# Masks signed and merged two units ahead, W2 kept with ones, factors B split once

## The chip, the cores and the metric

One core of a Trainium2 chip runs the whole program. Times are device microseconds of one execution; the kernel before has 816.58 us (median of three runs, 813.87 to 817.21).

## The reference

Eight sequences of 256 tokens with 1024 features go through four residual layers, x = x + layer(x), in float32:

```python
x = x + einsum('bsi,boi->bso', x, w0[ids0])                                  # layer 0: a matrix per batch
x = x + x @ W1.T + b1 + ((x @ A1[id]) @ B1[id]) * 2.0                         # layer 1: shared matrix, rank 16
x = x + x @ W2.T + b2 + einsum('bsi,bio->bso', x, 2 * mask - 1) * coeff[b]    # layer 2: a mask per batch
x = x + x @ W3.T + b3 + (x @ A3[id].T) @ B3[id].T                             # layer 3: shared matrix, rank 16
```

The masks are int32, 1024 x 1024 for each batch.

## The kernel before

The batches form two groups of four, and a group goes through the four layers in turn (layers 0 to 3 of group 0, then of group 1); features lie on partitions, and all activations stay in SBUF. Every float32 operand is split into a high and a low half in TensorE's fast float32 format (fp32r), and a product is three matmuls: high x high, high x low, low x high (L971, L972, L973). ScalarE's copy makes a high half (L448), VectorE's subtraction the low half (L688 for weights, L755, L777, L804 for activations).

Weights come in units of 128 output columns by 1024 inputs, 512 KB. Layers 0 and 2 have 32 units per group, two (the two batches of a pair) for each of 16 output tiles; a unit is 24 matmuls of 256 columns. Layers 1 and 3 work on a pair of 512 columns with a seven-product scheme (A11, A12, S1 to S4, A22; 14 units), with sums of weight blocks made on VectorE (L705 to L720) in group 0 alone. Group 0 writes the split units to HBM and group 1 reads them back.

A unit lands in one of RAW = 6 slots (SyncE's queue, `load_unit`, L292; a slot is free when the unit six before is multiplied). Its high half goes to one of HI = 4 slots, its low half overwrites the raw slot. In layer 2 the raw mask is first signed in place by ScalarE (`sign`, L477: 2 x mask - 1), then VectorE's `merge` (L735) multiplies it by the batch's coefficient and adds the W2 tile from one of two `aux` slots (GpSimd's queue loads the 8 W2 tiles twice per group, L391). The engines' orders are written out by hand. In layer 2 ScalarE's `own_layer` runs copy of unit i, then sign of i + 1; VectorE's runs low half of i, then merge of i + 1. At each tile VectorE's `drain` adds the PSUM bank (and in layer 2 the bias) to the running value `val` (L745, L747); the result is split by `result_hi` and `result_lo` for the next layer.

In `shared` (layers 1 and 3) ScalarE begins each sum (L445: bank plus bias into `val`), VectorE's `finish_sum` adds the second bank (L814); after layer 1 `sum_hi` and `sum_lo` (L777) split it, one sum at a time. The low-rank part multiplies by A (L1031), splits the result (`product_hi`, `product_lo`, L835) and multiplies by B (L1038). Factor B of each of the four batches is loaded in eight copies of its 16 rows, 512 KB, and split by two ScalarE instructions and one VectorE instruction per batch (L825) at tiles 10 to 13 of the layer before.

## Time and profile before

| | us |
|---|---|
| median of three runs | 816.58 |
| profiled execution | 814.71 |
| its span, first to last instruction | 812.9 |
| TensorE, VectorE, ScalarE busy | 743.9, 559.4, 412.2 |
| mean granted clock of TensorE | 0.985 |

Busy times of different engines overlap; matmul ends are modelled, so a busy TensorE is not one at its peak.

### The profile page before, as it was taken

The numbers are of one execution on the slowest core, as the hardware profiler recorded it, in microseconds if no ns is written. First come the engines' busy times: TensorE is split into PE (matmuls) and PEld (weight loads), VectorE is DVE, ScalarE is ACT, GpSimd is POOL, SyncE is SP. The second block draws the span as 40 slices with busy tenths as digits, with TensorE's granted clock in tenths as the row PEclk, the third lists the DMA queues.
The fourth block names the chain that finished last, engine by engine and source line by source line (L and its number), as shares of the span: only waits on it lengthen the run. The fifth ranks groups of instructions, "written<-read, shape, count | busy, mean of one in ns | idle before, by whom it ended". The sixth has DMA issues, their size and how long they took to land.

```text
span 812.9 us, 11983 instructions
## 1 busy us (share of the span) xinstructions
PE 743.9 (92%) x4800; PEld 675.0 (83%) x4800; DVE 559.4 (69%) x613; ACT 412.2 (51%) x498; POOL 75.4 (9%) x145
## 2 busy tenths in 40 slices
PE   2999999999788878899999999999979888899995
PEld 2999988788788877778899999888868887788884
DVE  3867879757788898887637775660478888968012
ACT  4646744544566686626325574442345666834210
POOL 1000021130000001122430000000000000001012
PEclk9999999999899999989999999999989999999999
DMA  8685595695587656769999756445446877464542
GB/s 319 227 299 182 182 361 207 233 359 185 157 311 252 226 197 234 276 217 386 388 372 354 254 181 235 156 156 206 140 146 196 334 232 216 160 236 151 206 147 104
DMA packets 59098, 190.67 MB, mean 235 GB/s; under 512 B 6802, under 2 KB 12946, under 8 KB 59042
## 3 DMA queue, kind: packets, MB, share of 16 engines
q1 hardware_dynamic: 41218, 128.99, 46.2%
q0 software_dynamic: 16672, 58.81, 19.7%
q10 hardware_dynamic: 1152, 2.10, 0.8%
q8 instruction: 38, 0.62, 0.3%
q14 instruction: 18, 0.15, 0.1%
HBM read 152.13 MB, written 37.75 MB: 234 GB/s over the span
## 4 chain that ended last, share of the span: by engine, by line
PE 43%; DVE 24%; issue 12%; ACT 11%; DMA 6%; SPq 2%; POOL 1%; POOLq 0%; DVEq 0%; ACTq 0%
PE bank L971 14%; PE bank L972 13%; PE bank L973 13%; DVE w_lo_f L735 10%; ACT w_hi L448 9%; DVE w_lo L688 4%; DMA w_lo_f<-w_dram 3%; DVE val L814 2%; PE bank L1031 2%; DMA kept_lo<-w_lo 2%; DVE act_f L799 2%; ACT act L448 1%; DVE act L804 1%; DVE lora_b L825 1%; PE bank L1038 1%
## 5 line engine op out<-in xcount | busy, mean ns | idle before, releaser
L971 PE MATMUL bank<-act,w_hi 128*128 128x256 f32 (+1 forms) x1472 | 474.9, 323 | 56.4 <-DVE w_lo L688 54.9
L972 PE MATMUL bank<-act,w_hi 128*128 128x256 f32 (+1 forms) x1472 | 468.3, 318 | 0.0
L973 PE MATMUL bank<-act,w_lo 128*128 128x256 f32 (+1 forms) x1472 | 467.5, 318 | 0.0
L971 PEld LDWEIGHTS bank<-act,w_hi 128*128 128x128 f32 x1472 | 283.8, 193 | 86.0 <-DVE w_lo L688 41.7
L973 PEld LDWEIGHTS bank<-act,w_lo 128*128 128x128 f32 x1472 | 283.9, 193 | 17.9
L972 PEld LDWEIGHTS bank<-act,w_hi 128*128 128x128 f32 x1472 | 284.1, 193 | 16.1
L688 DVE TENSOR_TENSOR w_lo<-w_lo_f,w_hi 128x1024 fp32r<-128x1024 f32 x148 | 180.9, 1223 | 91.9 <-ACT w_hi L448 91.8
L448 ACT ACTIVATE w_hi<-w_lo_f 128x1024 fp32r<-128x1024 f32 x148 | 156.0, 1055 | 162.6 <-DVE w_lo_f L735 62.5
L448 ACT ACTIVATE act<-val 128x512 fp32r<-128x512 f32 x112 | 69.5, 623 | 69.2 <-DVE val L814 40.7
L735 DVE SCALAR_TENSOR_TENSOR w_lo_f<-w_lo_f,coeff_sb,aux 128x1024 f32<-128x1024 f32 x64 | 81.9, 1280 | 29.1 <-ACT w_lo_f L477 27.2
L814 DVE TENSOR_TENSOR val<-bank,val 128x512 f32<-128x512 f32 x64 | 42.3, 685 | 55.2 <-PE bank L1038 55.2
L445 ACT ACTIVATE val<-bank,bias 128x512 f32<-128x512 f32 x64 | 41.9, 682 | 66.7 <-PE bank L973 66.7
L477 ACT ACTIVATE w_lo_f<-w_lo_f 128x1024 f32<-128x1024 int32 x64 | 66.7, 1043 | 4.6 <-DMA w_lo_f<-mask_dram 4.6
L391 POOL DMA_DIRECT2D aux<-w_dram x32 | 16.9, 529 | 373.7 <-DVE w_lo_f L735 365.7
L755 DVE TENSOR_TENSOR act<-val,act 128x512 fp32r<-128x512 f32 x64 | 43.9, 686 | 4.2 <-ACT act L448 4.2
L448 ACT ACTIVATE act<-act_f 128x1024 fp32r<-128x1024 f32 (+1 forms) x48 | 41.1, 906 | 6.6 <-DVE act_f L799 5.7
L777 DVE TENSOR_TENSOR act<-val,act 128x512 fp32r<-128x512 f32 x32 | 21.9, 692 | 23.9 <-ACT act L448 23.9
L804 DVE TENSOR_TENSOR act<-act_f,act 128x1024 fp32r<-128x1024 f32 x32 | 37.7, 1219 | 0.0
L381 POOL DMA_DIRECT2D kept_hi<-w_hi x28 | 14.9, 533 | 207.7 <-DVE w_lo L688 207.7
L448 ACT ACTIVATE w_hi<-aux 128x1024 fp32r<-128x1024 f32 x8 | 8.5, 1061 | 42.1 <-DVE aux L715 28.6
L400 POOL DMA_DIRECT2D out_dram<-val x32 | 17.3, 541 | 134.8 <-DVE val L814 133.9
L1031 PE MATMUL bank<-act,lora_a 128*32 128x256 f32 x256 | 29.7, 276 | 0.0
(35 smaller groups left out, 319.2 us busy)
## 6 DMA issues: line engine op xcount, KB each, us to landing
w_lo_f<-w_dram SPq DMA_DIRECT2D x92, 512.0 KB, 4.5
w_lo_f<-mask_dram SPq DMA_DIRECT2D x64, 512.0 KB, 4.1
aux<-w_dram POOLq DMA_DIRECT2D x32, 512.0 KB, 4.5
kept_hi<-w_hi POOLq DMA_DIRECT2D x28, 512.0 KB, 5.6
kept_lo<-w_lo POOLq DMA_DIRECT2D x28, 512.0 KB, 6.7
w_lo<-kept_lo SPq DMA_DIRECT2D x28, 512.0 KB, 4.5
w_hi<-kept_hi SPq DMA_DIRECT2D x28, 512.0 KB, 3.5
lora_b_f<-lb_dram SPq DMA_DIRECT2D x16, 512.0 KB, 4.4
```

The lines of the kernel that those rows point to most:

```text
L445: return nc.scalar.activation(dst, src, ACT.Identity, bias=b)
L448: return nc.scalar.activation(dst, src, ACT.Copy, scale=scale)
L477: nc.scalar.activation(raw_slot(u), raw_slot(u).bitcast(I32), ACT.Copy, scale=2.0, bias=-1.0).then_inc(sign_ready, 1)
L688: tt(lo_slot(u), src, hi_slot(u).bitcast(F32), ALU.subtract).then_inc(split_ready, 1)
L735: nc.vector.scalar_tensor_tensor(raw_slot(u), raw_slot(u), coeff_sb[:, batch:batch + 1], aux_slot(w % AUX), ALU.mult, ALU.add).then_inc(me ...
L755: tt(part(s, o % HT, 1), by_batch(val_tile(o, j)), part(s, o % HT, 0).bitcast(F32), ALU.subtract).then_inc(own_split, 1)
L804: tt(parts(s, 2 * i, 1), f32_pair(s, 2 * i), parts(s, 2 * i, 0).bitcast(F32), ALU.subtract).then_inc(t_split, 1)
L814: tt(v, (b if (half, j) in ((1, 1), (1, 2)) else a)[m][:, :], v, ALU.add).then_inc(sum_done, 1)
L971: nc.tensor.matmul(dst, lhs_hi, moving_hi, start=start, stop=False, skip_group_check=more)
L972: nc.tensor.matmul(dst, lhs_hi, moving_lo, start=False, stop=False, skip_group_check=more)
L973: return nc.tensor.matmul(dst, lhs_lo, moving_hi, start=False, stop=stop, skip_group_check=more)
L1031: last = nc.tensor.matmul(dst[0:ROWS, b * TOKENS:(b + 1) * TOKENS], a, part(s, k % HT, h)[:, b, :], start=(k == 0 and h == 0), stop=(k == ...
```

## The change

RAW becomes 7. In layer 2 ScalarE signs unit i + 2 after the copy of i, with the coefficient folded in (Identity with a per-partition scale of 2 x coeff and bias of -coeff), and VectorE merges i + 2 after the low half of i, by a plain add of W2. The layer's drain goes to ScalarE (`masked_drain`: bank plus bias into `val`); in place of adding the old value, ones are added to the diagonal blocks of W2 once, in layer 0 of group 0: GpSimd's queue loads each W2 tile, VectorE adds ones to 128 columns (`plus_one`), the tile is written to HBM (`kept_w2`) and read from there afterwards. Factor B is loaded once per batch into 16 partitions, all four batches are split by one ScalarE and one VectorE instruction, and SyncE copies the halves into place, 32 copies of 64 KB within SBUF per layer, 8 behind each of the last four unit loads of the layer before. In the shared layers a weight sum is made ahead of the previous unit's low half (`weights_ahead`), `finish_sum` of a tile comes before the split of the one before (`finish_and_split`), and signs and merges 0 to 4 of the masked layer lie between them.

```diff
-RAW, HI, AUX = 6, 4, 2
+RAW, HI, AUX = 7, 4, 2
+AHEAD = 2
+COPIES = STACK
+W2_AT = [1 + 3 * o // 2 for o in range(OT)]
...
# SyncE
-                    sp.dma_start(lora_b_raw[:, b * D:(b + 1) * D], pick(b_table, rows[b])).then_inc(
+                    sp.dma_start(lora_b_raw[b * RANK:(b + 1) * RANK, 0:D], pick(b_table, rows[b])).then_inc(
                         lora_loaded, 16)
+            def copy_lora(g, layer, b):
+                sp.wait_ge(lora_b_split, shared_layer(g, layer) + 1)
+                for h in range(2):
+                    src = lora_h[h * QUAD * RANK + b * RANK:h * QUAD * RANK + (b + 1) * RANK, :].bitcast(F32)
+                    for c in range(COPIES):
+                        at = (h * COPIES + c) * RANK
+                        sp.dma_start(lora_b[at:at + RANK, b * D:(b + 1) * D].bitcast(F32), src).then_inc(
+                            lora_b_ready, 16)
...
+                    if i >= OWN - QUAD:
+                        copy_lora(g, 1, i - (OWN - QUAD))
...
# GpSimd
-                pool.dma_start(aux_slot(w % AUX), w2[o, :, :]).then_inc(w2_loaded[w % AUX], 16)
+                pool.dma_start(aux_slot(w % AUX), kept_w2[o, :, :]).then_inc(w2_loaded[w % AUX], 16)
+            def keep_w2(o):
+                pool.wait_ge(w2_plus, o + 1)
+                pool.dma_start(kept_w2[o, :, :], aux_slot(o % AUX)).then_inc(w2_kept[o % AUX], 16)
+            def load_plain_w2(o):
+                if o >= AUX:
+                    pool.wait_ge(w2_kept[o % AUX], 16 * (o // AUX))
+                pool.dma_start(aux_slot(o % AUX), w2[o, :, :]).then_inc(w2_loaded[o % AUX], 16)
             def store(g, c, i):
...
+            pool.wait_ge(units_done, 1)
+            for o in range(AUX):
+                load_plain_w2(o)
+            for o in range(OT):
+                keep_w2(o)
+                if o + AUX < OT:
+                    load_plain_w2(o + AUX)
             for i in range(PRODUCTS):
                 if i == AT["A22", 1]:
+                    for s in range(AUX):
+                        pool.wait_ge(w2_kept[s], 16 * (OT // AUX))
                     for w in range(AUX):
                         load_w2(0, w)
                 spill(1, i)
...
# ScalarE
-                nc.scalar.activation(raw_slot(u), raw_slot(u).bitcast(I32), ACT.Copy,
-                                     scale=2.0, bias=-1.0).then_inc(sign_ready, 1)
+                j, b = 1 - i // (OWN // 2), i % PAIR
+                at = QUAD * g + PAIR * j + b
+                nc.scalar.activation(raw_slot(u), raw_slot(u).bitcast(I32), ACT.Identity,
+                                     scale=coeff_two[:, at:at + 1],
+                                     bias=coeff_neg[:, at:at + 1]).then_inc(sign_ready, 1)
...
+            def masked_drain(g, t):
+                j, o = 1 - t // OT, t % OT
+                act_e.wait_ge(units_done, unit(g, 2, 2 * t + 1) + 1)
+                identity(val_tile(o, j), own_bank(2, t)[:, :],
+                         bias[:, OT + o:OT + o + 1]).then_inc(own_drained, 1)
...
+            def lora_b_part(g, layer):
+                copy(lora_h[0:P // 2, :], lora_b_raw[0:P // 2, 0:D], LORA_SCALE[layer]).then_inc(lora_b_hi, 1)
...
+                        if layer == 2 and i + AHEAD < OWN:
+                            sign(g, i + AHEAD)
...
# VectorE
                 dve.wait_ge(sign_ready, OWN * g + i + 1)
-                dve.wait_ge(w2_loaded[w % AUX], 16 * (OT * g + w // AUX + 1))
-                nc.vector.scalar_tensor_tensor(
-                    raw_slot(u), raw_slot(u), coeff_sb[:, batch:batch + 1],
-                    aux_slot(w % AUX), ALU.mult, ALU.add).then_inc(merged, 1)
...
+                dve.wait_ge(w2_loaded[w % AUX], 16 * (OT // AUX + OT * g + w // AUX + 1))
+                tt(raw_slot(u), raw_slot(u), aux_slot(w % AUX), ALU.add).then_inc(merged, 1)
+            def plus_one(o):
+                dve.wait_ge(w2_loaded[o % AUX], 16 * (o // AUX + 1))
+                ap = aux_slot(o % AUX)[:, o * P:(o + 1) * P]
+                tt(ap, ap, one[:, :], ALU.add).then_inc(w2_plus, 1)
...
+            def weights_ahead(layer, n):
+                if n + 1 < PRODUCTS:
+                    shared_sum(layer, n + 1)
+                shared_weight(layer, n)
...
                             own_weight(g, layer, i)
-                            if layer == 2 and i + 1 < OWN:
-                                merge(g, i + 1)
+                            if i == OWN - 1 and g == 0:
+                                shared_sum(layer + 1, 0)
+                        if layer == 2 and i + AHEAD < OWN:
+                            merge(g, i + AHEAD)
                         if i == 2 * t + HI - 1 and t:
                             result_lo(g, layer, t - 1)
...
+            def finish_and_split(g, layer, first, last):
+                for n in range(first, last):
+                    finish_sum(g, layer, n)
+                    if layer == 1 and n > first:
+                        sum_lo(g, n - 1)
...
# end of a shared layer
-                for n in range(HT, 2 * HT):
-                    finish_sum(g, layer, n)
-                    if layer == 1:
-                        sum_lo(g, n)
-                if layer == 1:
-                    merge(g, 1)
+                finish_and_split(g, layer, HT, 2 * HT)
                 if next_group:
                     for t in range(OT, OT + HT):
                         next_lo(t)
                 next_weights(g, layer, 11)
-                for n in range(2 * HT, 3 * HT):
-                    finish_sum(g, layer, n)
-                    if layer == 1:
-                        sum_lo(g, n)
+                if layer == 1:
+                    sum_lo(g, 2 * HT - 1)
+                    merge(g, 1)
+                finish_and_split(g, layer, 2 * HT, 3 * HT)
+                next_weights(g, layer, 12)
                 if layer == 1:
                     merge(g, 2)
-                next_weights(g, layer, 12)
+                    sum_lo(g, 3 * HT - 1)
+                    merge(g, 3)
+                finish_sum(g, layer, 3 * HT)
+                next_weights(g, layer, 13)
                 if layer == 1:
-                    merge(g, 3)
-                for n in range(3 * HT, 3 * HT + 2):
-                    finish_sum(g, layer, n)
-                    if layer == 1:
-                        sum_lo(g, n)
-                next_weights(g, layer, 13)
-                for n in range(3 * HT + 2, 4 * HT):
-                    finish_sum(g, layer, n)
-                    if layer == 1:
-                        sum_lo(g, n)
+                    merge(g, 4)
+                    sum_lo(g, 3 * HT)
...
```

## Rows read from the trace of the kernel before

**Rows 1.** Page, parts 1 and 5: busy us (share); group, busy and mean ns, idle before.
```profile
PE 743.9 (92%) x4800; PEld 675.0 (83%) x4800; DVE 559.4 (69%) x613; ACT 412.2 (51%) x498; POOL 75.4 (9%) x145
...
L445 ACT ACTIVATE val<-bank,bias 128x512 f32<-128x512 f32 x64 | 41.9, 682 | 66.7 <-PE bank L973 66.7
```

**Rows 2.** Windows, one per layer: us, busy us by engine, clock, DMA share, GB/s.
```profile
14.30:108.93 94.63, 93.99 (x768) 93.75 (x769) 71.01 (x81) 56.28 (x66) 2.13 (x5) 1.00 0.69 238
108.93:197.20 88.27, 87.90 (x434) 73.56 (x433) 66.86 (x76) 42.12 (x56) 14.24 (x27) 1.00 0.74 275
197.20:318.79 121.59, 101.86 (x771) 96.00 (x769) 104.05 (x106) 79.88 (x89) 6.88 (x13) 0.97 0.67 221
318.79:413.20 94.41, 90.15 (x432) 75.56 (x433) 72.21 (x84) 43.76 (x58) 29.35 (x55) 0.96 0.88 318
413.20:506.72 93.52, 92.70 (x771) 92.30 (x770) 61.82 (x69) 49.30 (x57) 3.74 (x7) 1.00 0.76 275
506.72:594.20 87.48, 87.48 (x435) 73.74 (x434) 40.76 (x48) 31.17 (x43) 0.53 (x1) 1.00 0.48 169
594.20:716.98 122.78, 102.18 (x771) 96.33 (x770) 104.59 (x106) 80.66 (x90) 6.87 (x13) 0.97 0.66 221
716.98:804.60 87.62, 87.62 (x434) 73.70 (x432) 32.05 (x37) 21.71 (x29) 8.11 (x15) 1.00 0.49 171
```

**Rows 3.** Waits of TensorE: total us, times, longest.
```profile
PE bank L971 <- DVE w_lo L688: 54.9, 61, 14.3
PE bank L1038 <- DVE lora_h L835: 4.3, 1, 4.3
```

**Rows 4.** Timeline of ScalarE in group 1's masked layer: start, us, instruction, idle before.
```profile
643.88 1.06 ACT L448 ACTIVATE w_hi<-w_lo_f 128x1024 fp32r<-128x1024 f32 x1 [1.54 <-DVE w_lo_f L735]
644.84 1.04 ACT L477 ACTIVATE w_lo_f<-w_lo_f 128x1024 f32<-128x1024 int32 x1
645.79 0.61 ACT L448 ACTIVATE act<-val 128x512 fp32r<-128x512 f32 x1
647.43 1.06 ACT L448 ACTIVATE w_hi<-w_lo_f 128x1024 fp32r<-128x1024 f32 x1 [1.02 <-DVE w_lo_f L735]
```

**Rows 5.** Timeline of VectorE in the same stretch.
```profile
642.56 1.28 DVE L735 SCALAR_TENSOR_TENSOR w_lo_f<-w_lo_f,coeff_sb,aux 128x1024 f32<-128x1024 f32 x1
...
644.97 1.23 DVE L688 TENSOR_TENSOR w_lo<-w_lo_f,w_hi 128x1024 fp32r<-128x1024 f32 x1 [0.47 <-ACT w_hi L448]
646.12 1.28 DVE L735 SCALAR_TENSOR_TENSOR w_lo_f<-w_lo_f,coeff_sb,aux 128x1024 f32<-128x1024 f32 x1
```

**Rows 6.** Timeline of VectorE at the end of layer 1, groups 0 and 1.
```profile
178.66 0.69 DVE L814 TENSOR_TENSOR val<-bank,val 128x512 f32<-128x512 f32 x1
...
576.01 1.28 DVE L735 SCALAR_TENSOR_TENSOR w_lo_f<-w_lo_f,coeff_sb,aux 128x1024 f32<-128x1024 f32 x1 [26.18 <-ACT w_lo_f L477]
...
589.85 0.69 DVE L814 TENSOR_TENSOR val<-bank,val 128x512 f32<-128x512 f32 x1
591.23 0.69 DVE L777 TENSOR_TENSOR act<-val,act 128x512 fp32r<-128x512 f32 x1 [0.70 <-ACT act L448]
591.84 0.68 DVE L814 TENSOR_TENSOR val<-bank,val 128x512 f32<-128x512 f32 x1
```

**Rows 7.** Timeline of VectorE at the low-rank product, group 0, layer 3.
```profile
336.49 1.23 DVE L688 TENSOR_TENSOR w_lo<-aux,w_hi 128x1024 fp32r<-128x1024 f32 x1 [1.12 <-ACT w_hi L448]
```

**Rows 8.** Timeline of SyncE's queue while factors are loaded.
```profile
41.41 0.33 SPq L302 DMA_DIRECT2D lora_a_raw<-a_dram  x1
41.93 1.37 SPq L304 DMA_DIRECT2D lora_b_f<-lb_dram  x1
```

**Rows 9.** Page, part 6: DMA issues, KB each, median us to landing.
```profile
w_lo_f<-mask_dram SPq DMA_DIRECT2D x64, 512.0 KB, 4.1
aux<-w_dram POOLq DMA_DIRECT2D x32, 512.0 KB, 4.5
```

**Rows 10.** Timeline of ScalarE at the start.
```profile
19.96 1.06 ACT L448 ACTIVATE w_hi<-w_lo_f 128x1024 fp32r<-128x1024 f32 x1 [5.03 <-DMA w_lo_f<-w_dram]
```

More of the change, by code:

```diff
@@ L180, in build @@
         w2_loaded = [sem(f"w2_loaded{s}") for s in range(AUX)]
+        w2_plus = sem("w2_plus")
+        w2_kept = [sem(f"w2_kept{s}") for s in range(AUX)]
         spilled_hi = [sem(f"spilled_hi{s}") for s in range(HI)]
@@ L322, in load_shared @@
                             sp.wait_ge(merged, OWN)
+                        else:
+                            sp.wait_ge(w2_kept[half], 16 * (OT // AUX))
                         sp.dma_start(aux_slot(half), w[(2 + 0) * 2 + half, :, :]).then_inc(aux_loaded[half], 16)
@@ L358, in _ @@
                         load_lora(g, 3, a3, lb3)
+                    if i >= OWN - QUAD:
+                        copy_lora(g, 3, i - (OWN - QUAD))
                 for i in range(PRODUCTS):
@@ L552, in product_hi @@
                 act_e.wait_ge(h_summed, n + 1)
+                act_e.wait_ge(lora_b_ready, 16 * 2 * COPIES * QUAD * (shared_layer(g, layer) + 1))
                 b = bank_sets(layer)[1]
@@ L567, in own_layer @@
                             merged_weight(g, i)
-                            if i + 1 < OWN:
-                                sign(g, i + 1)
                         if i == 2 * t + HI - 1 and t:
+                            if layer == 2:
+                                masked_drain(g, t - 1)
                             result_hi(g, layer, t - 1)
+                        if layer == 2 and i + AHEAD < OWN:
+                            sign(g, i + AHEAD)
                     if layer == 0 and g == 0 and t < OT:
@@ L577, in own_layer @@
                         lora_a_part(g, layer + 1)
-                    if LORA_FROM <= t < LORA_FROM + QUAD:
-                        lora_b_part(g, layer + 1, t - LORA_FROM)
+                        lora_b_part(g, layer + 1)
+                if layer == 2:
+                    masked_drain(g, TILES - 1)
                 result_hi(g, layer, TILES - 1)
@@ L594, in shared @@
                 next_group = layer == 3 and g + 1 < GROUPS
+                for i in range(2):
+                    t_part_hi(g, layer, 0, i)
                 next_weights(g, layer, 0)
                 for i in range(2):
-                    t_part_hi(g, layer, 0, i)
+                    t_part_hi(g, layer, 1, i)
                 next_weights(g, layer, 1)
@@ L603, in shared @@
                 product_hi(g, layer, 0)
-                for n in range(1, 3):
-                    for i in range(2):
-                        t_part_hi(g, layer, n, i)
+                for i in range(2):
+                    t_part_hi(g, layer, 2, i)
                 next_weights(g, layer, 3)
@@ L637, in shared @@
                         sum_hi(g, n)
-                    sign(g, 1)
                 if next_group:
@@ L643, in shared @@
                 if layer == 1:
+                    sign(g, 1)
                     for n in range(2 * HT, 3 * HT):
@@ L649, in shared @@
                     sign(g, 3)
-                    for n in range(3 * HT, 3 * HT + 2):
-                        sum_hi(g, n)
+                    sum_hi(g, 3 * HT)
                 next_weights(g, layer, 13)
                 if layer == 1:
-                    for n in range(3 * HT + 2, 4 * HT):
+                    sign(g, 4)
+                    for n in range(3 * HT + 1, 4 * HT):
                         sum_hi(g, n)
@@ L668, in _ @@
             act_e.wait_ge(consts_loaded, 5 * 16)
+            copy(coeff_two[:, :], coeff_sb[:, :], 2.0).then_inc(coeff_ready, 1)
+            copy(coeff_neg[:, :], coeff_sb[:, :], -1.0).then_inc(coeff_ready, 1)
+            act_e.wait_ge(coeff_ready, 2)
             for g in range(GROUPS):
@@ L837, in product_lo @@
                 last.then_inc(h_ready, 1)
+            def weights_ahead(layer, n):
+                if n + 1 < PRODUCTS:
+                    shared_sum(layer, n + 1)
+                shared_weight(layer, n)
             def own_layer(g, layer):
                 for t in range(TILES):
-                    if t:
-                        drain(g, layer, t - 1)
+                    if t and layer == 0:
+                        drain(g, t - 1)
                     for i in (2 * t + HI - 1, 2 * t + HI):
@@ L857, in own_layer @@
                         next_lo(TILES - HT + t)
+                    if layer == 0 and g == 0 and t in W2_AT:
+                        plus_one(W2_AT.index(t))
                     if t == LORA_FROM:
                         lora_a_part(g, layer + 1)
-                    if LORA_FROM <= t < LORA_FROM + QUAD:
-                        lora_b_part(g, layer + 1, t - LORA_FROM)
-                drain(g, layer, TILES - 1)
+                        lora_b_part(g, layer + 1)
+                if layer == 0:
+                    drain(g, TILES - 1)
                 result_lo(g, layer, TILES - 1)
@@ L868, in next_weights @@
                     if g == 0:
-                        shared_sum(layer, n)
-                        shared_weight(layer, n)
+                        weights_ahead(layer, n)
                 elif layer == 1:
@@ L874, in next_weights @@
                     own_weight(g + 1, 0, n - PRODUCTS)
+            def finish_and_split(g, layer, first, last):
[3 more added lines that the diff above has]
+                        sum_lo(g, n - 1)
             def shared(g, layer):
                 next_group = layer == 3 and g + 1 < GROUPS
-                for n in range(2):
-                    for i in range(2):
-                        t_sum(g, layer, n, i)
+                for i in range(2):
+                    t_sum(g, layer, 0, i)
+                for i in range(2):
+                    t_sum(g, layer, 1, i)
                 next_weights(g, layer, 0)
```

61 lines of the change are left out of this document (23 added, 38 removed).

## The prediction

> **What bounds the kernel now.** I read the busy shares first. TensorE is busy 743.9 of 812.9 us, so most of the span is its own work [rows 1]. Then I cut the span into its eight layers, where the matmuls change between 512 and 256 columns (an own-weight or masked layer has 32 units of 24 matmuls, so about 768) [rows 2]. There the reader is to see four kinds. The masked layers, 197.20 to 318.79 and 594.20 to 716.98, last 121.59 and 122.78 us. The own-weight layers with the same number of matmuls last 94.63 and 93.52, with TensorE busy throughout and its granted clock at 1.00. Three of the four shared layers last 87.5 to 88.3 us; the one of group 0 behind the masked layer lasts 94.41. So the bound is TensorE everywhere but in three places, and the excess is 121.59 - 93.52 = 28.1, 122.78 - 93.52 = 29.3 and 94.41 - 88.27 = 6.1 us, 63.5 in all. The waits agree: TensorE waited 54.9 us for the subtraction that makes the low half of a weight, and 4.3 us once for the low half of the low-rank product [rows 3].
>
> Why the masked layers are slow stands in the timelines. ScalarE's high-half copies start at 643.88 and 647.43, 3.55 us apart, one unit [rows 4]. In between it signs the next mask (0.95 us later) and then waits 1.02 to 1.54 us for VectorE's merge. VectorE merges when the sign is there and then waits about 0.5 us for the copy [rows 5]. Copy, sign, merge, copy is a ring through two engines: 0.96 + 1.04 + 1.28 and the handoffs, the remainder to 3.55 being the tile's other work and waits. Neither engine is full: 104 and 80 us of 121.6 [rows 2]. TensorE at 93.52 / 32 = 2.92 us per unit waits for the ring.
>
> **The ring is opened (sign and merge two ahead).** After copy i ScalarE signs unit i + 2, and VectorE merges i + 2 after low half i. Copy i + 1 then needs a merge issued a unit before, so what is left is each engine's load. For a pair of units (one output tile, 5.84 us on TensorE): VectorE 2 low halves at 1.15 (from 644.97 to the next instruction at 646.12), 2 merges at the same, now plain adds (1.28 busy before, a plain subtraction 1.23), one result low half 0.69 [rows 5, 6]: 5.3. Its drain goes to ScalarE. ScalarE: 2 copies at 0.96, 2 signs at 0.95, the drain 0.68, the result's high half 0.61 [rows 1, 4]: 5.1, and about 0.15 because the copy waits for its own engine's drain to end. Both are under 5.84, by 0.5 us. So TensorE's 2.92 sets the pace again and both excesses go, 28.1 + 29.3, less what follows. The cover is thin: a lag is made up at 0.5 us per pair only. The sign changes from immediates to two per-partition operands; no row shows that form. Nearest from below is the sign as it is, 1.04, nearest from above the 682 ns for half the columns, doubled, 1.36 [rows 1, 4]. I take 1.04 to 1.15. At 1.36 ScalarE has 5.9 per pair against 5.84, 1 us per layer.
>
> The masks need the seventh slot. Load u is issued when unit u - 7 is done, 6 units or 17.5 us ahead of its use, and a mask lands 4.1 us after its issue; the sign then comes about 12 us ahead. The kept W2 tile is reloaded after the second merge of its slot and wanted three merges, some 7 us, later, against 4.5 to land [rows 9]. DMA share rises from 0.67 by 121.59 / 93.52 to 0.87, and the shared layer that ran at 0.88 had its loads [rows 2]. I put nothing here.
>
> **The start of a masked layer (sums reordered).** Before it, VectorE finishes a sum, waits for ScalarE's copy, splits it: 589.85 and 591.23, with 0.70 us of idle time, and the next sum at 591.84, 1.99 per sum for 12 sums [rows 6]. Issuing the next finish before the split makes 1.3 per sum. In group 1 VectorE's sequence cannot start before 576.01, when mask 0 has been loaded and signed (26.18 us of waiting, unchanged, because that load stands behind the last kept weight in SyncE's order) [rows 6]. From there to low half 3 it has 5 merges, 4 low halves and 24 half-size instructions (1.29 for two): 9 x 1.15 + 24 x 0.645 = 25.8, which ends at 601.8 if it never waits. With the waits of the last copy chain (finish, ScalarE's copy 0.6, high half 1.0, low half 1.2) I come to about 606. TensorE wants unit 3 at 594.2 + 3 x 2.92 = 603.0. So 0 to 3.3 us stay; I take 3.2. In group 0 the first sum starts at 178.66, 18.5 before TensorE's end of the layer, and in group 1 behind the merge at 577.2, 17.0 before: 1.5 to 2 us better, 1.2. Together **4.4**.
>
> **The shared layer behind it.** The low-rank product was late because VectorE came late out of the masked layer and then waited for ScalarE twice, 1.12 us each, in the weight sums [rows 7]. Drains on ScalarE free VectorE some 5 us sooner, and a sum issued ahead of the previous low half takes these waits away. My walk has the low half ready 0.8 us before it is wanted, so of 0 to 6.1 I keep **1.0**. The two products of factor B now also wait for all copies, but these land about 20 us before.
>
> **Factors B split once.** Eight half-height instructions on ScalarE and four on VectorE become one and one in each of four layers; they were beside the path except in the masked layers, where they are part of the excess. The price is on SyncE: 32 copies of 64 KB within SBUF, 8 behind each of the last four unit loads. A 64 KB load holds SyncE for 0.52 us (41.41 to 41.93), and the issue behind it took 1.37 [rows 8]; these are the two ends for a copy, and I take 0.52, the row of the same size. Count from the issue of load 28, when TensorE starts unit 22; the first shared weight is wanted 10 units or 29.2 us later. The copies wait for VectorE's split, until about 1.3 in an own-weight layer and 3.6 in a masked one. 36 issues take 18.7, so the first shared load goes out at 20.5 or 22.8 and lands 4.5 later at 25.0 or 27.3; a small sum, high and low half are some 2.7 more (1.06 and 1.23 of it the halves [rows 4, 5]): 27.7 or 30.0 against 29.2. In the masked layer mask 31 is issued at 17.6 and lands at 21.7; its sign stands ahead of copy 30 on ScalarE and its merge ahead of low half 30 on VectorE, which ends near 25.2 against 8 x 2.92 = 23.4. I take 2.0 per masked layer and 0.5 per own-weight layer: **5**. Each 0.1 us more per copy costs 3.2 per masked layer, and in an own-weight layer as much once its spare 1.5 us are used.
>
> **W2 with ones.** 8 loads and 8 stores of 512 KB on GpSimd's queue from the end of the first unit, 8 small adds on VectorE. In this layer VectorE is busy 71 of 94.6 us and the DMA engines 0.69 [rows 2], so the middle hides them. Not the start: ScalarE waits there for weights (5.03 us before the third unit) [rows 10], and the first 1 MB of W2, 3.3 us at the 318 GB/s of the busiest stage [rows 2], may stand between. 0 to 3.3, I take **1**. The two tiny products with the coefficient lie in ScalarE's waits for weights.
>
> **The sum.** Profiled execution 814.71 (span 812.9 and 1.8 around it; the median of the three runs shown, 816.58, is 1.9 above it). 814.7 - 63.5 + 4.4 + 1.0 + 5.0 + 1.0 = 762.6: **763 us**.
>
> **Rivals.** *Everything is covered* (chance 0.17): copies overlap, the walk at the starts was pessimistic. 814.7 - 63.5 = 751, less the few stalls of the other layers, 744 to 754. For it: slack of several units once a lead exists. Against it: 0.5 us per pair builds that lead slowly.
>
> *The copies are held by the transfer, not the issue* (0.13). At 0.65 us each it is 6.2 per masked and 3 per own-weight layer, 18 in place of 5: 776. For it: they stand in one queue with 512 KB loads. Against: the 64 KB load held SyncE no longer with such loads around it [rows 8]. The Trainium skill speaks against this edit (SBUF — State Buffer, section on the DMA port swizzle): what partitions a transfer touches decides how many of 16 ports it uses, and 16 partitions reach 4 of them, 104 GB/s measured there. By that figure an estimate for 64 KB is 0.63 us per copy, and the sum would be about 774; no row here shows a 16-partition transfer.
>
> *ScalarE or the transfers set the masked pace* (0.10): sign near its upper end, or W2 late, 3.1 to 3.3 us per unit, 64 x 0.18 to 0.38 is 12 to 24 more, 774 to 787. For it: both engines are above 0.87 of the pace. The Trainium skill (ScalarE: Activation LUTs, What ACT_TABLE_LOAD costs) adds about 93 ns per pointer operand; by it the sign would be near 1.23 and ScalarE's pair 5.6, still below 5.84, and the sum stands.
>
> *The ring stays closed* (0.03), because some wait that I overlook ties merge i + 2 to copy i + 1. The pace stays 3.55 and only the starts and the shared layer gain, 16 us: 799.
>
> *Slower: SyncE's queue* (0.04). One mechanism, the 32 copies ahead of the first shared weights, four times. At 1.0 us per copy they cost 2 + 15.4 per masked and 13.9 per own-weight layer, 63 us, and the time is 820; at 1.37, 869. It decides from 1.0 us per copy. For it: the issue of 1.37; against it: the 0.52 before it [rows 8].
>
> **The numbers.** The forecast, 755 to 770, has 0.53; with the rivals the range that leaves out about 1 in 10 is 746 to 788. A measurement of this kernel tells 0.5%, 4 us, from no change. Faster by more 0.94, within it 0.02, slower 0.04.
>
> **What would show it.** Right: masked layers of 95 to 99 us, with high-half copies 2.9 apart; no or small waits for the signed masks; the shared layer of group 0 behind it near 89; the largest waits of TensorE at unit 3 of a masked layer and at units 30 to 32. SyncE's copies 0.5 us apart. Wrong: copies spaced by 0.7 or more with TensorE waiting at each layer's end; a masked pace over 3.1; VectorE waiting for the W2 tile.

## The result and the profile after

The changed kernel takes 789.7 us (median of 4 runs, 788.5 to 790.7) against 816.3 for the kernel before on the same chip: ratio 0.968, 95% interval 0.965 to 0.970. It is faster, as forecast, but 27 us short of the 763 and 1.7 us above the upper end of the range. All accounts below are of the profiled execution: 790.24 us, span 788.4.

The first view is the same cut into eight layers as [rows 2]; columns: from and to, us, busy us (and instructions) of TensorE, its weight loads, VectorE, ScalarE, GpSimd, granted clock, DMA share, GB/s.

```profile
14.33:116.07 101.74, 96.09 (x769) 95.33 (x769) 65.78 (x83) 48.27 (x59) 8.47 (x16) 0.98 0.90 297
116.07:205.64 89.57, 87.79 (x432) 73.75 (x433) 72.17 (x83) 47.19 (x60) 16.34 (x31) 1.00 0.77 287
205.64:310.50 104.86, 95.56 (x770) 94.80 (x769) 87.78 (x89) 86.04 (x97) 9.06 (x18) 0.97 0.79 253
310.50:397.98 87.48, 87.48 (x435) 73.76 (x434) 66.62 (x78) 42.33 (x56) 26.28 (x50) 1.00 0.93 347
397.98:492.57 94.59, 92.31 (x770) 92.14 (x769) 60.24 (x69) 42.96 (x51) 4.57 (x9) 1.00 0.80 255
492.57:580.14 87.57, 87.57 (x433) 73.85 (x434) 39.85 (x47) 34.95 (x46) 0.53 (x1) 1.00 0.54 193
580.14:692.48 112.34, 98.96 (x770) 98.03 (x769) 86.24 (x87) 83.18 (x95) 6.86 (x13) 0.94 0.74 236
692.48:780.12 87.64, 87.64 (x434) 73.70 (x432) 31.30 (x36) 22.75 (x30) 8.11 (x15) 1.00 0.49 176
```

The masked layers fell by 16.7 and 10.4 us and the shared layer of group 0 behind the first by 6.9. But the first layer *rose* by 7.1, and the masked layers are still 12.7 and 20.1 above 92.2, which is 32 units of 2.88 us. The first question is whether the ring was opened. ScalarE in the middle of group 1's masked layer (start, us, instruction):

```profile
641.53 1.04 ACT L497 ACTIVATE w_hi<-w_lo_f 128x1024 fp32r<-128x1024 f32 x1
642.48 1.23 ACT L528 ACTIVATE w_lo_f<-w_lo_f,coeff_neg,coeff_two 128x1024 f32<-128x1024 int32 x1
643.61 1.05 ACT L497 ACTIVATE w_hi<-w_lo_f 128x1024 fp32r<-128x1024 f32 x1
...
646.93 1.04 ACT L497 ACTIVATE w_hi<-w_lo_f 128x1024 fp32r<-128x1024 f32 x1
```

It was. Two units take 5.40 us (641.53 to 646.93) where one took 3.55 [rows 4], with no waits, and TensorE starts a unit every 2.88. ScalarE runs ahead until a load stops it. So the lost time is at the ends of the layers, and the waits say what is late there (total us, times, longest):

```profile
DVE w_lo_f L793 <- ACT w_lo_f L528: 54.7, 19, 27.3
...
PE bank L1037 <- DVE w_lo L748: 41.0, 13, 14.3
...
ACT w_lo_f L528 <- DMA w_lo_f<-mask_dram: 29.0, 8, 5.5
```

TensorE's 61 waits for a low half, 54.9 us [rows 3], are now 13, but they still hold 41.0: few and long. ScalarE's sign waits for masks that have not landed. Why they come late stands in SyncE's queue at the end of group 0's masked layer (start, us, number of DMAs issued):

```profile
268.81 3.21 SPq L305 DMA_DIRECT2D w_lo_f<-mask_dram  x2
276.80 4.98 SPq L327 DMA_DIRECT2D lora_b<-lora_h  x8
281.82 0.59 SPq L305 DMA_DIRECT2D w_lo_f<-mask_dram  x1
282.45 5.05 SPq L327 DMA_DIRECT2D lora_b<-lora_h  x8
287.54 1.10 SPq L305 DMA_DIRECT2D w_lo_f<-mask_dram  x1
288.68 4.94 SPq L327 DMA_DIRECT2D lora_b<-lora_h  x8
293.67 0.58 SPq L305 DMA_DIRECT2D w_lo_f<-mask_dram  x1
294.29 5.22 SPq L327 DMA_DIRECT2D lora_b<-lora_h  x8
299.56 1.53 SPq L305 DMA_DIRECT2D w_lo_f<-w_dram  x3
```

and in ScalarE's timeline beside it:

```profile
287.00 1.24 ACT L528 ACTIVATE w_lo_f<-w_lo_f,coeff_neg,coeff_two 128x1024 f32<-128x1024 int32 x1 [5.08 <-DMA w_lo_f<-mask_dram]
...
292.11 1.24 ACT L528 ACTIVATE w_lo_f<-w_lo_f,coeff_neg,coeff_two 128x1024 f32<-128x1024 int32 x1 [2.91 <-DMA w_lo_f<-mask_dram]
...
297.87 1.24 ACT L528 ACTIVATE w_lo_f<-w_lo_f,coeff_neg,coeff_two 128x1024 f32<-128x1024 int32 x1 [2.33 <-DMA w_lo_f<-mask_dram]
```

Between two masks stand eight copies, so masks are issued 5.7 to 6.1 us apart where TensorE uses one every 2.88. A mask goes out at 281.82, 287.54 and 293.67, and the signs start 4.2 to 5.2 us later. TensorE's last four units each start 5.49, 4.41, 6.45 and 5.26 us after the one before. In group 1's masked layer it is 7.21, 4.35, 6.41 and 5.25. In the first layer the queue does the same to plain weights; the first eight copies alone take 7.69 us there:

```profile
83.08 7.69 SPq L327 DMA_DIRECT2D lora_b<-lora_h  x8
...
108.98 2.00 SPq L305 DMA_DIRECT2D w_lo_f<-w_dram  x4
```

The start of group 1's masked layer has a cause of its own, in VectorE's timeline:

```profile
563.04 1.23 DVE L793 TENSOR_TENSOR w_lo_f<-w_lo_f,aux 128x1024 f32<-128x1024 f32 x1 [27.26 <-ACT w_lo_f L528]
...
579.24 1.22 DVE L748 TENSOR_TENSOR w_lo<-w_lo_f,w_hi 128x1024 fp32r<-128x1024 f32 x1 [2.18 <-ACT w_hi L497]
...
585.58 1.23 DVE L748 TENSOR_TENSOR w_lo<-w_lo_f,w_hi 128x1024 fp32r<-128x1024 f32 x1 [1.65 <-ACT w_hi L497]
```

Its chain of sums cannot begin before 563.04, as before [rows 6], because mask 0 stands behind the last kept weight in SyncE's order. Then it waits twice for a high half.

### The profile page after: what moved, and what is told of

Its sections match the earlier page's. It is cut to its first block, busy times and chain, and to the rows that moved or that the text cites. A ratio compares the mean times of both kernels' runs of the same rounds, so it can differ in the third digit from the quotient of the medians.

```text
span 788.4 us, 12090 instructions
## 1 busy us (share of the span) xinstructions
PE 733.4 (93%) x4800; PEld 675.4 (86%) x4800; DVE 515.8 (65%) x577; ACT 415.0 (53%) x504; POOL 83.7 (11%) x161
## 4 chain that ended last, share of the span: by engine, by line
PE 55%; DVE 11%; DMA 11%; SPq 9%; ACT 8%; issue 6%; POOL 0%; POOLq 0%; ACTq 0%; DVEq 0%
PE bank L1037 17%; PE bank L1038 17%; PE bank L1039 17%; SPq L327 6%; ACT w_lo_f L528 4%; ACT w_hi L497 3%; DVE w_lo L748 3%; DMA kept_w<-aux 3%; PE bank L1097 3%; DVE w_lo_f L793 2%; DMA w_lo_f<-mask_dram 2%; DMA aux<-kept_w 2%; DMA w_lo_f<-w_dram 2%; PE bank L1104 1%; DMA aux<-w_dram 1%
## 5 line engine op out<-in xcount | busy, mean ns | idle before, releaser
L748 DVE TENSOR_TENSOR w_lo<-w_lo_f,w_hi 128x1024 fp32r<-128x1024 f32 x148 | 180.4, 1221 | 83.3 <-ACT w_hi L497 83.0
L793 DVE TENSOR_TENSOR w_lo_f<-w_lo_f,aux 128x1024 f32<-128x1024 f32 x64 | 78.1, 1221 | 58.4 <-ACT w_lo_f L528 54.7
L494 ACT ACTIVATE val<-bank,bias 128x512 f32<-128x512 f32 x96 | 64.1, 680 | 92.3 <-PE bank L1039 92.3
L528 ACT ACTIVATE w_lo_f<-w_lo_f,coeff_neg,coeff_two 128x1024 f32<-128x1024 int32 x64 | 78.8, 1231 | 29.0 <-DMA w_lo_f<-mask_dram 29.0
L497 ACT ACTIVATE act<-act_f 128x1024 fp32r<-128x1024 f32 (+1 forms) x48 | 42.7, 911 | 19.4 <-DVE act_f L856 13.5
L421 POOL DMA_DIRECT2D aux<-kept_w x32 | 16.9, 529 | 328.3 <-DVE w_lo_f L793 322.1
L812 DVE TENSOR_TENSOR act<-val,act 128x512 fp32r<-128x512 f32 x64 | 43.9, 686 | 11.9 <-ACT act L497 11.7
L1097 PEld LDWEIGHTS bank<-act,lora_a 128*32 128x32 f32 x256 | 27.6, 108 | 2.0
```

Of the source, the lines that this page charges most:

```text
L494: return nc.scalar.activation(dst, src, ACT.Identity, bias=b)
L497: return nc.scalar.activation(dst, src, ACT.Copy, scale=scale)
L528: nc.scalar.activation(raw_slot(u), raw_slot(u).bitcast(I32), ACT.Identity, scale=coeff_two[:, at:at + 1], bias=coeff_neg[:, at:at + 1]).t ...
L748: tt(lo_slot(u), src, hi_slot(u).bitcast(F32), ALU.subtract).then_inc(split_ready, 1)
L793: tt(raw_slot(u), raw_slot(u), aux_slot(w % AUX), ALU.add).then_inc(merged, 1)
L812: tt(part(s, o % HT, 1), by_batch(val_tile(o, j)), part(s, o % HT, 0).bitcast(F32), ALU.subtract).then_inc(own_split, 1)
```

## The experiments

My theory was that the copies hold SyncE's queue (issue time) and that this alone makes the ends late. The rival was that the transfers themselves fill the DMA engines. A second question was mask 0. The kernel before, timed beside the runs, has medians of 815.5 to 816.7 us, so that the medians of different runs can be compared.

**e1: three copies behind each of eleven loads, in place of eight behind each of four.**

```
-LORA_FROM = 10
+LORA_FROM = 6
+COPY_FROM, COPIES_EACH = 21, 3
...
-                    if i >= OWN - QUAD:
-                        copy_lora(g, 1, i - (OWN - QUAD))
+                    if i >= COPY_FROM:
+                        copy_lora(g, 1, i)
```

> The changed kernel with factor B split at tile 6 instead of 10 and its 32 copies issued three behind each unit load from load 21, in place of eight behind each of the last four. Theory (SyncE's issue time): a copy holds SyncE 0.63 us, 32 in a block plus the wait for the split make the last unit loads 6 us apart; with three per load (1.9 + 0.5 us) SyncE keeps up with TensorE's 2.9 per unit, and the stalls at the ends of the layers go: masked layers 104.9 to about 95.5 and 112.4 to 100.5, layer 0 of group 0 101.7 to 95, together 790 to about 760. Rival (the transfer itself, 16 partitions): three copies at 0.6 and a load of 1.3 fill 3.2 us per unit, so the delay is only spread, about 775. Rival (ScalarE, whose sign takes 1.23 us): the ends stay, 787 to 791.

Measured: 772.6 us (ratio 0.941, 0.934 to 0.948; its four runs lie between 763.8 and 776.4). The masked layers are 99.8 and 104.1, but the first layer stayed at 101.7. SyncE is no longer late, and still ScalarE waited for masks: one issued at 276.65 was signed at 289.48. The windows of this kernel at the end of that layer (columns as above) show why; the changed kernel's row for the second window follows.

```profile
255.00:275.00 20.00, 20.00 (x168) 19.95 (x167) 17.21 (x18) 16.66 (x19) 2.12 (x4) 1.00 0.96 265
275.00:292.00 17.00, 13.13 (x102) 12.21 (x102) 11.93 (x12) 12.96 (x15) 0.53 (x1) 1.00 1.03 325
```

```profile
275.00:292.00 17.00, 14.55 (x122) 14.37 (x121) 11.07 (x11) 9.05 (x11) 0.53 (x1) 1.00 0.73 192
```

At a share of 0.73 the engines had time left in the changed kernel; at 0.96 to 1.03 they have none here. In the first layer VectorE waited for a W2 tile behind them:

```profile
96.92 0.29 DVE L802 TENSOR_TENSOR aux<-aux,one 128x128 f32<-128x128 f32 x1 [8.39 <-DMA aux<-w_dram]
```

Issue time alone is refuted as the whole cause.

**e2: the same bytes in few issues.** The split factor is stored once and read back by eight transfers of 256 KB, each into 16 partitions.

```
+sp.dma_start(kept_lb[n].rearrange("h b r n -> (h b r) n"), lora_h[:, :].bitcast(F32))
...
-sp.dma_start(lora_b[at:at + RANK, b * D:(b + 1) * D].bitcast(F32), src)   # x32
+sp.dma_start(lora_b[at:at + RANK, :]..., kept_lb[n][h, :, :, :]...)       # x8
```

> The changed kernel with the copies at the same place, but nine transfers per layer in place of 32: one store of the split halves to HBM behind load 28, then eight loads of 256 KB into 16 partitions each, four behind load 30 and four behind load 31. The bytes into each group of 16 partitions are the same. Theory (SyncE's issue time): 9 issues of 0.5 to 0.6 us cost about 5 us in place of 20, the loads of the last units go out nearly on time; about 762. Rival (transfer): 256 KB over few ports take about 2.5 us each, eight take 20 us as before, and the time stays at 783 to 790.

Measured: 797.1 us (0.975, 0.974 to 0.977), slower than the changed kernel and than either expectation. The profiled execution took 787.8, the other four 795.4 to 797.5; what they lose beyond it no trace shows. Nine issues hold SyncE for 4.5 us in place of 20, and group 0's masked layer is still 102.1 long, group 1's 108.6. The last mask of group 0 was issued at 282.61 and signed at 296.72, after ScalarE had waited 8.13 us for it. Two windows of e2, while the 256 KB transfers move and just behind them:

```profile
280.00:304.00 24.00, 18.89 (x145) 18.52 (x144) 13.51 (x14) 12.73 (x15) 0.53 (x1) 0.89 1.03 215
304.00:309.00 5.00, 5.00 (x37) 4.98 (x37) 4.37 (x6) 3.94 (x5) 1.36 (x3) 0.87 1.03 410
```

Both stretches have all engines busy, but the one with transfers into 16 partitions moves 215 GB/s where the one with loads into 128 alone moves 410. The 256 KB transfers land 1.7 to 2.3 us apart. The Trainium skill (SBUF — State Buffer, section on the DMA port swizzle) says that 16 partitions reach 4 of 16 ports, 104 GB/s measured there with 1 MB; worked out from that, an estimate for 256 KB is 2.5 us. These runs agree in direction and come out a little faster. So the copies cost twice: 0.6 us of the queue each, and DMA time out of proportion to their bytes. Either makes a layer's end late when the copies stand together there: in the changed kernel the queue, with the engines at 0.73, in e1 and e2 the engines, with SyncE ahead.

**e3: masks 0 to 2 of group 1 issued among the last kept weights.**

```
+masks = range(MASKS_EARLY if g else 0)
 for i in range(PRODUCTS):
     load_shared(g, 1, i, w1)
+    if i - (PRODUCTS - MASKS_EARLY) in masks:
+        load_mask(g, i - (PRODUCTS - MASKS_EARLY))
...
```

> The changed kernel with the first three masks of group 1 loaded behind kept weights 11, 12 and 13 in SyncE's order, not behind all of them. Theory: the start of group 1's masked layer is late (6.9 us of stalls at its units 2 to 4) because mask 0 stands behind the last kept weight, which waits for its slot; with the mask some 11 us earlier VectorE's first merge does not wait, its order of sums ends before TensorE does, and the layer starts like group 0's or better: 0 to 2.5 us of stalls, 784 to 786. Rival (VectorE's sums are paced by TensorE's products anyway): no change, 789 to 791.

Measured: 778.5 us (0.954, 0.952 to 0.956), 11 less than the changed kernel. Group 1's masked layer fell from 112.34 to 102.72, and its start now stalls 2.4 us, like group 0's. The first merge:

```profile
555.32 1.23 DVE L798 TENSOR_TENSOR w_lo_f<-w_lo_f,aux 128x1024 f32<-128x1024 f32 x1 [21.68 <-ACT w_lo_f L533]
```

The cause of the long start is shown. e3 gained more than expected: of the 9.6 us the start has 4.4. Elsewhere in the layer nothing was edited, but the granted clock over it is 1.00 in place of 0.94, and unit 30 took 2.95 us in place of 5.25.

**e4: the ring closed again**, one unit ahead, all else as changed.

```
-AHEAD = 2
+AHEAD = 1
...
-                    sign(g, 4)
...
-                    merge(g, 4)
```

> The changed kernel with sign and merge one unit ahead, as before (and four signed and merged before the layer, not five); drain, slots, copies and W2 as changed. Theory (the ring copy, sign, merge, copy sets 3.55 us per unit): the sign now takes 1.23, so the middle of the masked layers goes from 2.88 to 3.5 us per unit, 2 x 27 x 0.6 = 33 more, partly hiding the stalls at the ends: 812 to 822. Rival (the drain's move to ScalarE and the seventh slot made the pace): the middle stays under 3.1, 790 to 796.

Measured: 833.6 us (1.020, 1.019 to 1.022). Units alternate between 3.40 and 4.82 us, 4.11 in the mean, above the 3.55 of before:

```profile
663.38 1.06 ACT L497 ACTIVATE w_hi<-w_lo_f 128x1024 fp32r<-128x1024 f32 x1 [1.29 <-DVE w_lo_f L792]
664.35 0.67 ACT L494 ACTIVATE val<-bank,bias 128x512 f32<-128x512 f32 x1
665.05 0.63 ACT L497 ACTIVATE act<-val 128x512 fp32r<-128x512 f32 x1
665.59 1.23 ACT L528 ACTIVATE w_lo_f<-w_lo_f,coeff_neg,coeff_two 128x1024 f32<-128x1024 int32 x1
668.11 1.06 ACT L497 ACTIVATE w_hi<-w_lo_f 128x1024 fp32r<-128x1024 f32 x1 [1.29 <-DVE w_lo_f L792]
```

In a closed ring the drain (0.67 + 0.63) and the longer sign stand *in* the ring; two ahead they are only load. The two-ahead order is worth 44 us, more than the whole gain of 27.

**e5: copies thin and early**: two behind each load from load 16 on. **e6: e5 and e3 together.**

```
-LORA_FROM = 10
+LORA_FROM = 3
+LOAD_LORA_AT = 8
+COPY_FROM, COPIES_EACH = 16, 2
...
```

> The changed kernel with factor B loaded behind unit load 8, split at tile 3, and its 32 copies issued two behind each unit load from load 16 on. With three per load the queue's transfers had filled the DMA engines (share 0.96 to 1.03) and masks landed up to 12.8 us after their issue; a copy cost about 0.34 us of all 16 engines beside 0.63 us of SyncE. Theory (both are prices, and either alone delays the weights): per unit 1.3 + 0.65 + 2 x 0.34 = 2.6 us of transfers and 1.8 us of SyncE's time, both under TensorE's 2.9, so the ends of the layers lose their stalls: masked layers about 95.5 and 100.5, layer 0 of group 0 about 95.5, 758 to 763. Rival (the transfers of 16 partitions take 0.6 us each whatever stands around them): 3.2 us per unit, 768 to 774 as with three. Rival (the ends are slow for another reason): 786 or more.

> The thin copies and the early masks of group 1 together. Theory (two separate causes): the gains add, about 9 below the thin copies alone, 750 to 756. Rival (the early masks gained in group 1's transfers at the layer's end, not at its start): no more than 3 below the thin copies alone.

Measured: e5 762.9 us (0.936, 0.934 to 0.939), e6 760.7 (0.934, 0.931 to 0.937). In SyncE's queue of e5 the copies fit between two loads:

```profile
243.71 0.33 SPq L307 DMA_DIRECT2D w_lo_f<-mask_dram  x1
244.08 1.14 SPq L331 DMA_DIRECT2D lora_b<-lora_h  x2
246.79 0.33 SPq L307 DMA_DIRECT2D w_lo_f<-mask_dram  x1
```

Load and two copies take 1.5 of the 2.88 us, and the last units of every layer are 2.88 to 2.98 apart. The 27 us between the changed kernel and e5 are, by that, what the place of the copies cost, together with the load and split of factor B, which e5 also moves forward. With e3 the gain is small, and the two gains that I expected to add did not: group 1's masked layer fell by 2.5 (99.26 to 96.76), the medians differ by less than their intervals. In the profiles the stalls at its start fell from 7.1 to 2.5 as in e3. But 2.1 came back in its middle, most of it behind a merge that waited 3.06 us for its W2 tile.

On e6 as base, four parts by themselves. **e7: VectorE drains the masked layer again, W2 without ones.** **e8: six slots.** **e9: the old order of sums. e11: the sign with immediates, the merge with the coefficient.**

```
# abridged, one edit after another
-                                masked_drain(g, t - 1)                     # e7, ScalarE
+nc.vector.scalar_tensor_tensor(val_tile(o, j), own_bank(layer, t)[:, :],   # e7, VectorE
+    bias[:, OT + o:OT + o + 1], val_tile(o, j), ALU.add, ALU.add)
-RAW, HI, AUX = 7, 4, 2                                                     # e8
+RAW, HI, AUX = 6, 4, 2
-                    if layer == 1 and n > first:                           # e9
-                        sum_lo(g, n - 1)
+                    if layer == 1:
+                        sum_lo(g, n)
...
-                scale=coeff_two[:, at:at + 1], bias=coeff_neg[:, at:at + 1] # e11
+                scale=2.0, bias=-1.0
```

> Thin copies and early masks, with the masked layer's drain back on VectorE (bank plus bias plus old value, 0.74 us per tile) and W2 read plain; the tiles with ones are still made and written in layer 0, but not used. Theory (the cover is thin, 0.5 us per pair of units): VectorE has 5.3 + 0.74 = 6.0 us per pair against TensorE's 5.77, so the masked layers run at 3.0 us per unit or a little more: 3 to 6 us per layer, 758 to 766. Rival (VectorE's slack is larger, because instructions overlap): no change within 2 us.

> Thin copies and early masks with six weight slots in place of seven. Theory (as predicted, signing two ahead needs the seventh slot): a mask is issued 14.4 us ahead of its use in place of 17.3, lands 4.6 to 7 us later, and the chain sign, merge, copy, low half with the other unit's work between takes 8 to 9: ScalarE waits for masks and TensorE with it, 760 to 775. Rival (14.4 us are enough): no change within 2 us.

> On the version with thinned copies and early masks (760.7 us), only the order of the last sums is put back: VectorE finishes a sum, waits for ScalarE's copy of it and splits it, before it finishes the next. Before the change each such sum took 1.99 us on VectorE, 0.70 of it idle, against 1.3 by the new order. Theory (the term of the prediction for the start of a masked layer): 12 sums lose some 0.6 us each, 7 us of VectorE, of which the new order's own stall of 2.4 us at the fourth unit shows that VectorE has nothing to spare there: each masked layer 4 to 7 us longer, 769 to 775. Rival: the waits for single high halves, not the order of finish and split, set the end of VectorE's sequence; then the waits only change places and the time stays within 760 to 764. Both: shared layers 87.5, middle units of the masked layers 2.88 apart.

> On the version with thinned copies and early masks (760.7 us), the sign is as before the change (immediates 2 and -1 in place of two per-partition operands) and the merge multiplies by the coefficient again as it adds the W2 tile. Both theories: the sign falls from 1.23 to 1.04 us. Theory: TensorE sets the pace of the masked layers at 2.88 us per unit, so a ScalarE that is 0.38 us per pair lighter is worth nothing, and the merge in its older form costs VectorE about 0.06 more: 759 to 763. Rival: the masked layers are bound by ScalarE where they start and where they stall (it signs five masks ahead of the layer); then 0.19 us on each of these signs shows at the fourth unit: 1 us less per masked layer, 757 to 759.

Measured: e7 780.2 us (0.956, 0.955 to 0.958), masked layers 106.9 each, pairs of units 6.59 us apart against 5.76: the drain on ScalarE is worth 20 us. The 6.59 are more than VectorE's load of 6.0, because a wait of 0.70 in every pair comes on top: ScalarE waits for VectorE's drain and VectorE's merge for the sign behind it, a ring again. In e7, ScalarE and VectorE:

```profile
627.27 0.63 ACT L506 ACTIVATE act<-val 128x512 fp32r<-128x512 f32 x1 [1.80 <-DVE val L814]
...
629.07 1.23 DVE L798 TENSOR_TENSOR w_lo_f<-w_lo_f,aux 128x1024 f32<-128x1024 f32 x1 [0.70 <-ACT w_lo_f L537]
```

e8 762.7 (0.937, 0.934 to 0.940), no difference from e6 that these intervals tell. e9 775.6 (0.950, 0.947 to 0.952), 15 us longer; masked layers 103.7 and 104.1, 13.4 together more than in e6; the units at the start of the first stand 5.41, 9.09, 5.29 and 3.27 apart. Its VectorE waits behind every sum, like [rows 6]:

```profile
193.55 0.68 DVE L880 TENSOR_TENSOR val<-bank,val 128x512 f32<-128x512 f32 x1
194.94 0.69 DVE L843 TENSOR_TENSOR act<-val,act 128x512 fp32r<-128x512 f32 x1 [0.70 <-ACT act L506]
195.55 0.68 DVE L880 TENSOR_TENSOR val<-bank,val 128x512 f32<-128x512 f32 x1
```

e11 760.5 (0.933, 0.931 to 0.935): the sign fell from 1231 to 1047 ns, the merge rose from 1221 to 1281, the time is the same.

**e10: on e6, the high halves of units 1 and 2 ahead of the sign and sum that stood before them at the end of the shared layer.**

```
-                    sign(g, 2)
                 next_weights(g, layer, 12)
                 if layer == 1:
+                    sign(g, 2)
                     sign(g, 3)
-                    sum_hi(g, 3 * HT)
                 next_weights(g, layer, 13)
                 if layer == 1:
+                    sum_hi(g, 3 * HT)
                     sign(g, 4)
```

> On the version with thinned copies and early masks (760.7 us), ScalarE's order at the end of the shared layer ahead of a masked one is changed: the high halves of units 1 and 2 come one instruction earlier, ahead of the sign of unit 2 and of the first high half of the last four sums. Theory: the stall of 2.4 us at the fourth unit of both masked layers comes from VectorE waiting 2.18 and 1.65 us for exactly these high halves. The sign and the activation's half-size copy that no longer stand ahead are 1.23 and 0.63 us: each wait shrinks by about that, and the stall by 1.2 to 2.4 us in each masked layer, 756 to 758.5. Rival: the merges and low halves behind the waits are late by their own work (VectorE has no idle time left once the waits go elsewhere), the stall stays 2 us or more: 760 to 762.

Measured: 754.2 us (0.925, 0.923 to 0.928). Of VectorE in e10, the two waits that were 2.18 and 1.65 us (here in group 0), and ahead of them one of the first layer:

```profile
97.48 0.29 DVE L808 TENSOR_TENSOR aux<-aux,one 128x128 f32<-128x128 f32 x1 [7.24 <-DMA aux<-w_dram]
...
190.45 1.23 DVE L757 TENSOR_TENSOR w_lo<-w_lo_f,w_hi 128x1024 fp32r<-128x1024 f32 x1 [1.05 <-ACT w_hi L506]
...
198.85 1.22 DVE L757 TENSOR_TENSOR w_lo<-w_lo_f,w_hi 128x1024 fp32r<-128x1024 f32 x1 [1.05 <-ACT w_hi L506]
```

Both are 1.05 now, the stall at the fourth unit fell from 2.4 to 0.3 us, and the masked layers are 92.9 and 93.3. The first row is what was left: in the first layer, 101.5 us long in this profile, the DMA engines are full (0.96 to 1.01 from 20 to 100 us) and W2 tiles land later than VectorE wants them.

**e12: on e10, the eight additions of ones further apart.**

```
-W2_AT = [1 + 3 * o // 2 for o in range(OT)]
+W2_AT = [1 + 13 * o // 7 for o in range(OT)]
```

> On the version with the changed tail (754.2 us; its six runs lie between 752.2 and 760.1) the eight additions of ones to W2 tiles stand two output tiles apart, at tiles 1, 2, 4, 6, ... 14 of the first layer, in place of three every two. In the profiled run of that version the DMA engines are fully busy from 40 to 100 us, a W2 tile lands every 10 to 11 us where VectorE wants one every 8.6, VectorE waits 3.73 and 7.24 us for the last two, and TensorE stalls 4.62. Theory: the W2 tiles in their chain of load, add, store are the late ones; at 11.5 us apart VectorE never waits, the first layer is 95 us in each run, and the upper runs fall: 751 to 754 with a spread of 3 us or less. Rival: the saturated engines are the cause and hit the weight loads next, which TensorE then waits for; the first layer stays above 97 us in the profile and the time is 753 to 758. Another: the last W2 tile holds back the weights that need its slot at the start of the shared layer, which then is longer than 87.5 us.

Measured: 752.4 us (0.924, 0.921 to 0.927), the lowest median. The first layer and the masked ones of e12:

```profile
15.30:109.87 94.57, 94.13 (x769) 93.92 (x770) 69.88 (x86) 49.33 (x61) 10.62 (x21) 1.00 0.97 328
...
197.34:290.69 93.35, 93.01 (x770) 92.40 (x769) 85.58 (x87) 84.94 (x96) 8.39 (x17) 1.00 0.91 292
...
560.09:654.26 94.17, 93.56 (x771) 92.64 (x769) 82.07 (x82) 82.32 (x93) 6.33 (x12) 1.00 0.87 279
```

In its profile VectorE never waits for a W2 tile to add to. The time is not told apart from e10's, and one of six runs was still at 757.6, so the spread that I expected to vanish did not.

## Why the prediction was wrong

The step that failed is the price of the copies, "32 copies of 64 KB within SBUF", taken at 0.52 each and 5 us in all; they cost about 31. The second term that was too small is the start of the masked layers, 4.4 against 9.4. Of the signs of being wrong that I had named, TensorE's waits at the layers' ends came, with copies 0.63 to 0.72 apart. The ledger, profiled execution against profiled execution, all from the cut into layers and the distances of units (2.88 each where nothing is late):

| step | predicted | measured |
|---|---|---|
| copies of factor B | 5.0 | 31.3: first layer 7.1 (101.74 - 94.63), layer behind it 1.3, masked ends 10.1 and 11.7, group 1's first layer 1.1 (2.4 at its end, less 1.3 of stalls that the kernel before had in its middle) |
| start of the masked layers | 4.4 | 9.4: 2.5 and 6.9 |
| low-rank product, shared layer of group 0 | 1.0 | -0.8: 87.48 against the 88.27 that I aimed at |
| W2 with ones | 1.0 | 0: first units 4.41, 3.58, 2.98 apart, before 4.41, 3.68, 2.97 |
| middle of the masked layers | 0 | -1.3: two times 92.2 in place of 93.52, and 1.3 lost at one place of group 1 |

762.6 + 26.3 + 5.0 - 1.8 - 1.0 - 1.3 = 789.8, against 790.24.

*Copies.* The walk was right, its prices were not. From the issue of load 28 to the first shared load I counted 36 issues at 0.52 behind a split 1.3 us later and wrote 20.5, where the terms give 20.0. In the first layer it took 28.6 (80.34 to 108.98): the copies began 2.7 later, and the 35 issues from there on took 0.74 us each (25.9 / 35), a copy alone 0.72. The load then landed at 32.8 in place of 25.0; with the 2.7 of the walk it is 35.5 against 29.2, 6.3 late, and 7.1 was measured. In the masked layer an issue took 0.65 (22.76 / 35), a copy alone 0.63, and the copies began 5.1 later, not 3.6. So mask 31 went out at 22.0, not 17.6, and 2.0 becomes 6.4. 3.7 us of the 10.1 remain. 2.4 of them are TensorE's clock: before units 28, 29 and 30 it waited 2.45, 1.30 and 3.31 us, and then unit 30 ran at the lower of its two levels, 1.2 GHz. The windows are unit 26 and unit 30:

```profile
283.02:285.90 2.88, 2.88 (x27) 2.88 (x26) 0.15 (x1) 0.00 (x0) 0.00 (x0) 1.00 0.95 255
302.25:307.51 5.26, 5.26 (x24) 5.26 (x25) 4.72 (x6) 3.72 (x5) 0.85 (x2) 0.50 0.98 385
```

The last 1.3 are open. The row of the same size was no row of the same kind: the factor load reads HBM into 128 partitions, the copy moves from SBUF to SBUF into 16.

*The clock* has no term in the prediction, which prices a wait by its length alone. Unit 30 of group 1's masked layer took 5.26 us at 0.50 as well (after a wait of 3.37), and its unit 3 took 4.47 at 0.62 (after 4.00). In all three the next unit's low half was ready in time, so the time was lost: 2.4 + 2.4 + 1.6, an estimate of 6 of the 27 us, which stands in the ledger under the copies and the start. Two more stretches at 0.50, from 109.8 and from 673.0, were followed by a further wait and cost nothing that the trace shows.

*The rival of the held copies* had the right price and 13 us too little: it gave 776 at 0.65 per copy, near what was measured, took the split on time and had no clock. Whether the transfer is what holds SyncE, as it says, no run shows; e1 and e2 show that the transfers count beside the issue. *The slower rival*, the same queue at 1.0 us per copy, did not come in; 0.63 and 0.72 lie below its point.

*Start.* The walk missed that ScalarE's order puts a sign (1.23, not 1.04 to 1.15) and a sum's half ahead of the two high halves that VectorE waits for (2.18 and 1.65 us; e10), and the clock above. That mask 0 holds group 1's start was seen, its price was not: 4.4 us of the 6.9 went with it in e3.

*Right:* the ring and the pace (2.88 per unit, e4), the drain on ScalarE (e7), the reordered sums (e9: 13 us of masked layers without them), W2, and more than expected of the low-rank product. The sign took 1231 ns, 188 more than before. The Trainium skill (ScalarE: Activation LUTs, What ACT_TABLE_LOAD costs) states about 93 ns per pointer operand, and these rows agree. e11, which puts the sign back and makes the merge 60 ns longer, has the same time. *Wrong without effect:* the seventh slot, which I called needed; e8 tells no difference, though only with the copies thinned.

## What to carry to other kernels

Price a new transfer by a row of its own kind (source, destination, partitions), count what it takes of the queue and of the DMA engines, and place it where the queue has idle time in every period, not in a block ahead of the next loads. When an engine's load is cut, follow the next in-order wait on the *other* engine: two instructions in ScalarE's order were worth 6.6 us (e6 to e10), a block of copies 27. Count a wait of TensorE for more than its length when the clock falls behind it.

## What the hardware did that I had not expected

- A 64 KB copy from SBUF to SBUF held SyncE for 0.63 us in a row of eight and 0.57 in a pair, a 512 KB load between the pairs 0.33.
- While transfers into 16 partitions moved (e2), all DMA engines were full (share 1.03) at 215 GB/s; loads into 128 partitions alone reached 410 at the same share.
- Behind waits of 2.45, 1.30 and 3.31 us TensorE's granted clock was 0.50, and a unit took 5.26 us in place of 2.88.
